# A graph network on one core: edge counts taken from a stage of their own into the edge loop, and a first edge layer in f32 with 128 rows

## The edit

- The count stage is gone. Each of the 208 steps of the edge loop now counts 8 items: VectorE makes their one-hots in two operations, TensorE multiplies them into two PSUM banks (each cleared first by a one-row matmul), ScalarE copies 500 and 400 columns out, VectorE adds the 100 columns shared with the step before, and SyncE stores 900 columns.
- The first layer of the edge network is one f32 matmul of 512 columns. Its 128 rows hold 24 attributes; the other 104 hold ones and meet rows of zero weights. The splitting of the attributes on VectorE and their packing on ScalarE are gone, and a load brings 24 rows of attributes in place of 88.
- The edge weights have one PSUM bank in place of two, the hidden layer one in place of two; the counts have the two that are freed.
- A loop of unread products ahead of the first layer stands in the code with a count of zero (`KEEP = 0`), so none is issued.

The diff, cut to its core:

```diff
-SLOTS = P // WIN
-PITCH = 8 * BANK // SLOTS
-PER_BANK = BANK // PITCH
+PER_BANK = BANK // VW
+SLOTS = 9
 GI = SLOTS - 1
-NGR = -(-(NCH + NWIN - 1) // GI)
+NGR = NG
+NSTG = 4
+KEEP = 0
...
-        WQ = 6 * BANK
+        WQ = 5 * BANK
+        CNT = 6 * BANK
...
+            def store_counts(g, j, first=False):
+                sp.wait_ge(cnt_carried, 1)
+                sp.sem_inc(cnt_carried, -1)
+                if not first:
+                    sp.wait_ge(cnt_stored, 16)
+                    sp.sem_inc(cnt_stored, -16)
+                    sp.sem_inc(stage_free, 1)
                 to, = load_regs(ET.SP, to_row, g, 1, CPITCH - GCOLS)
-                sp.dma_start(c_dram[:, ds(to, GCOLS)], stage_c[:, g % 2, :]).then_inc(cnt_stored, 16)
+                sp.dma_start(c_dram[:, ds(to, GCOLS)], stage_c[:, j, :]).then_inc(cnt_stored, 16)
...
-            for gr in range(NGR):
-                act.wait_ge(hot_used, UNITS * (gr + 1))
...
-                for b in range(8):
-                    a.copy(stage_c[:, gr % 2, b * PER_BANK * VW:(b + 1) * PER_BANK * VW].rearrange("p (n c) -> p n c", c=VW),
...
-            def pack_attrs(gb):
-                act.wait_ge(parts_a, 1)
-                act.sem_inc(parts_a, -1)
-                a.copy(attrs_b[:, gb, :], top_half(attrs_t[0:PA, gb, :])).then_inc(ab_ready, 1)
...
+            def counts_out(j):
+                act.wait_ge(items_in, 1)
+                act.sem_inc(items_in, -1)
+                act.wait_ge(stage_free, 1)
+                act.sem_inc(stage_free, -1)
+                n = PER_BANK * VW
+                a.copy(stage_c[:, j, 0:n], ps[:, CNT:CNT + n]).then_inc(bank_free[0], 1)
+                a.copy(stage_c[:, j, n:GCOLS], ps[:, CNT + BANK:CNT + BANK + GCOLS - n]).then_inc(chain_o, 1)
...
-            def body0(ahead):
+            def body0(ahead, first=False):
                 for j in range(STEPS):
                     silu(j % 2)
-                    pack_attrs(1 - j % 2)
+                    if not first or j:
+                        counts_out((j - 1) % STEPS)
                     if j < ahead:
                         one_hot_nodes((j + 2) % STEPS)
...
+            v.memset(attrs_t[:], 1.0)
...
+            def hots(dst, n, e, g, buf):
+                shape = [P, GI, n // 2, 2]
+                return v.tensor_tensor(pairs(dst[:, buf, :, :]), pairs(iota_b[:, 0:n].unsqueeze(1)).to_broadcast(shape),
+                                       e[:, ds(g * GI, GI), :].unsqueeze(2).to_broadcast(shape), ALU.is_equal)
...
+            def carry_on(at, j):
+                dve.wait_ge(cnt_out, 1)
+                dve.sem_inc(cnt_out, -1)
+                first = stage_c[:, j % NSTG, 0:VW]
+                v.tensor_tensor(first, first, stage_c[:, (j - 1) % NSTG, ds(at, VW)], ALU.add).then_inc(chain_c, 1)
...
-                b = WQ + (j % 2) * BANK
+            def step0(gi, slot, j, make=None, finish=True, chain_on=True, more=True, carry=True):
+                b = WQ
...
-                if make is not None and attrs_too:
-                    attr_rest(j % 2, 1, A_AT[1])
+                if more:
+                    hots_lo(gi + 1, j + 1)
...
-                if make is not None and attrs_too:
-                    attr_rest(j % 2, 2, A_AT[2])
+                if more:
+                    hots_key(gi + 1, j + 1)
...
+                if carry:
+                    carry_on(at, j - 1)
...
+            def count(g, j):
+                at = load_regs(ET.PE, off_row, g * GI, GI, CNT_TOP)
+                pe.wait_ge(hot_ready, 1)
+                pe.sem_inc(hot_ready, -1)
                 for i in range(GI):
...
+                    if i % (PER_BANK - 1) == 0:
+                        b = i // (PER_BANK - 1)
+                        pe.wait_ge(bank_free[b], 1)
+                        pe.sem_inc(bank_free[b], -1)
+                        t.matmul(ps[:, CNT + b * BANK:CNT + b * BANK + VW], zeros_bf[0:1, 0:P], zeros_bf[0:1, 0:VW],
                                  start=True, stop=False, skip_group_check=True)
...
+                    last = t.matmul(ps[:, ds(at[i] + CNT, VW)], lo_c[:, j % 2, i, :], key_c[:, j % 2, i, :],
+                                    start=False, stop=True, skip_group_check=True)
...
-                for s in range(3):
-                    last = t.matmul(ps[:, HID + gb * BANK:HID + (gb + 1) * BANK], w_in3[:, s, :],
-                                    attrs_b[:, gb, :], start=(s == 0), stop=(s == 2))
...
+                for _ in range(KEEP if busy is not None else 0):
+                    t.matmul(ps[:, HID:HID + BANK], ones_bf[:], oh_n[:, busy, :], start=True, stop=True)
+                t.matmul(ps[:, HID:HID + BANK], w_in[:], attrs_t[:, gb, :], start=True, stop=True).then_inc(hid_mm, 1)
...
-            dve.sem_inc(wq_free, 2)
+            dve.sem_inc(wq_free, 1)
...
+            def step_pe(e, j, scatter=True):
+                n = 2 * G if scatter else G
+                tiles = load_regs(ET.PE, t_rows[:].rearrange("p n s g -> p (n s g)"), e * 2 * G, n, NT - 1)
+                edge_weights(j, tiles[:G])
+                hidden((j + 1) % 2, j)
+                count(e, j)
+                if scatter:
+                    scatter0((j - 2) % STEPS, tiles[G:])
```

More of the change, by code:

```diff
@@ L62 @@
 NS3 = 3
-assert NPOS % P == 0 and NBLK * DB >= N and NBLK * BLKC <= CPITCH
+assert NPOS % P == 0 and NPOS >= NCH + NWIN - 1 and NSTG == STEPS and NBLK * DB >= N and NBLK * BLKC <= CPITCH
 def gnn(nc, x, src_rows, dst_rows, ew_rows, attrs, w_rad1, b_rad1, w_rad2, b_rad2, w_sph1, b_sph1, w_sph2, b_sph2,
@@ L291, in gnn @@
         hot_ready = sem("hot_ready")
-        hot_used = sem("hot_used")
+        hot_free = sem("hot_free")
+        items_in = sem("items_in")
+        bank_free = [sem(f"bank_free{i}") for i in range(2)]
+        chain_o = sem("chain_o")
         cnt_out = sem("cnt_out")
+        chain_c = sem("chain_c")
         cnt_carried = sem("cnt_carried")
+        stage_free = sem("stage_free")
         cnt_stored = sem("cnt_stored")
@@ L385, in _ @@
             n = 0
-            for dst, s in (*((w_in[r:r + F8, 0:D], w_rad1) for r in A_AT),
-                           *((w_in[r + F8:r + F, D:2 * D], w_sph1) for r in A_AT),
+            for dst, s in ((w_in[0:F8, 0:D], w_rad1),
+                           (w_in[F8:F, D:2 * D], w_sph1),
                            (b_in[0:D, :], b_rad1.rearrange("(d a) -> d a", a=1)),
@@ L434, in _, with body_in @@
             sp.wait_ge(items_ready, 1)
-            with sp.Fori(0, NB) as it:
+            def body_in(it, store):
                 for hb in range(2):
@@ L443, in _ @@
                         load_attrs(gb, cs[gb * G:gb * G + G])
+                        if store is not None:
+                            store(hb * 2 + gb)
+            body_in(0, None)
+            body_in(1, lambda j: store_counts(j, j, j == 0))
+            with sp.Fori(2, NB) as it:
+                body_in(it, lambda j: store_counts(it * STEPS - STEPS + j, j))
             load_attrs(0, load_regs(ET.SP, c_row, NI, G, NIP - 1))
-            sp.wait_ge(cnt_stored, 16 * NGR)
+            for j in range(STEPS):
+                store_counts(NG - STEPS + j, j)
+            sp.wait_ge(cnt_stored, 16)
             sp.wait_ge(nodes_start, 1)
@@ L604, in one_hot_nodes, with counts_are_out @@
                 a.activation(oh_n[:, j, :], d, ACT.Relu, bias=ones[:, 0:1], scale=-1.0).then_inc(ohn_ready, 1)
-            pack_attrs(0)
             one_hot_nodes(0)
             one_hot_nodes(1)
-            def body0(ahead):
+            def counts_out(j):
[6 more added lines that the diff above has]
+                a.copy(stage_c[:, j, n:GCOLS], ps[:, CNT + BANK:CNT + BANK + GCOLS - n]).then_inc(chain_o, 1)
+            def counts_are_out():
+                act.wait_ge(chain_o, 1)
+                act.sem_inc(chain_o, -1)
+                act.sem_inc(bank_free[1], 1)
+                act.sem_inc(cnt_out, 1)
+            def body0(ahead, first=False):
                 for j in range(STEPS):
                     silu(j % 2)
-                    pack_attrs(1 - j % 2)
+                    if not first or j:
+                        counts_out((j - 1) % STEPS)
                     if j < ahead:
                         one_hot_nodes((j + 2) % STEPS)
-            with act.Fori(0, NB - 1) as it:
+                    if not first or j:
+                        counts_are_out()
+            act.sem_inc(stage_free, NSTG)
+            body0(STEPS, True)
+            with act.Fori(1, NB - 1) as it:
                 body0(STEPS)
             body0(STEPS - 2)
+            counts_out(STEPS - 1)
+            counts_are_out()
             act.sem_inc(edges_done, 1)
@@ L755, in _ @@
             dve.wait_ge(tcrow_mm, 1)
-            v.tensor_copy(t_row[:], ps[0:1, 0:NIP])
+            by_step = ps[0:1, 0:NG * G].rearrange("p (n g) -> p n g", g=G)
+            v.tensor_copy(t_rows[:, :, 0, :], by_step)
+            v.memset(t_rows[:, 0:2, 1, :], 0)
```

(116 more changed lines are left out.)

99 lines of the change are left out of this document (21 added, 78 removed).

## The program it belongs to

```python
w_ij = silu(edge_attr_8 @ W_rad1 + b_rad1) @ W_rad2 + b_rad2
w_ij = w_ij + silu(edge_attr_16 @ W_sph1 + b_sph1) @ W_sph2 + b_sph2
alpha = (q[dst] * w_ij * k[src]).reshape(-1, 8, 8).sum(-1) / sqrt(8) * edge_weight[:, None]
agg = segment_sum(alpha[..., None] * v[src], dst, 3125) / 32
x = layernorm(x + agg)
h = gat_layer(x, src, dst, ...)       # attention: softmax over the edges of each node
h = gat_layer(h, src, dst, ...)
x = layernorm(x + h)
```

## Baseline

| What | Value |
|---|---|
| Median of three runs | 2897.57 us (2895.62 to 2900.46) |
| The profiled execution: its own time, its span | 2900.8 us, 2899.0 us |
| Busy: TensorE, VectorE, ScalarE, GpSimd | 69%, 74%, 54%, 60% |
| Granted TensorE clock, mean over the span | 0.688 of full |
| Clock from 260 to 720, 720 to 1750, 1800 to 2899 us | 0.54, 0.68, 0.80 |
| Edge loop, 900 to 1600 us: steps | 137, so 5.11 us a step |
| The same stretch: VectorE's wait for edge weights | 72.4 us in 95 waits |

### Its profile

How to read it: one execution, slowest core, us unless ns; L and a number is a source line. 1 busy time by engine, 2 the same in 40 slices (tenths; PEclk the granted TensorE clock), 3 DMA queues, 4 the chain that set the end, 5 groups by cost and what they waited for, 6 DMA issues and landing times. The chain is left out here.

```text
span 2899.0 us, 49544 instructions
## 1 busy us (share of the span) xinstructions
PE 2006.8 (69%) x11558; PEld 1162.5 (40%) x11560; DVE 2133.7 (74%) x4538; ACT 1574.0 (54%) x2754; POOL 1729.9 (60%) x1309
## 2 busy tenths in 40 slices
PE   5465566558888889898899863666666736666666
PEld 3233333336666667676677651111111211111112
DVE  4544444438888888888888867888888588888874
ACT  1133333345555555555555423778877647777784
POOL 7588200007777777777777003777777547777774
PEclk6555555557676666667766655888777967878787
DMA  2355444433333333333333251111111201111000
GB/s 57 100 199 209 182 174 167 182 145 111 111 110 110 107 109 110 109 110 108 110 110 110 59 212 47 79 80 80 80 80 73 86 0 80 80 79 80 0 0 11
DMA packets 148480, 293.24 MB, mean 101 GB/s; under 512 B 35082, under 2 KB 112554, under 8 KB 139930
## 3 DMA queue, kind: packets, MB, share of 16 engines
q1 hardware_dynamic: 120250, 234.39, 22.0%
q0 software_dynamic: 28128, 57.66, 7.2%
HBM read 204.08 MB, written 87.86 MB: 101 GB/s over the span
## 5 line engine op out<-in xcount | busy, mean ns | idle before, releaser
L495 POOL DMA_INDIRECT edge_mem<-table,edge_mem x832 | 906.0, 1089 | 610.7 <-DVEq L905 338.7
L536 POOL TENSOR_TENSOR node_mem<-node_mem 128x896 f32<-128x896 f32 x350 | 726.4, 2086 | 197.8 <-ACT node_mem L629 142.7
L1064 DVE SCALAR_TENSOR_TENSOR node_mem<-ps,edge_mem 128x448 f32<-128x448 f32 x700 | 409.5, 621 | 165.2 <-ACT ps L638 109.0
L638 ACT ACTIVATE ps<-node_mem 128x448 f32<-128x448 f32 x700 | 435.9, 623 | 167.9 <-POOL node_mem L536 93.3
L629 ACT ACTIVATE node_mem<-node_mem 128x448 f32<-128x448 f32 x700 | 458.0, 655 | 0.0
L1039 DVE SCALAR_TENSOR_TENSOR ps<-edge_mem,node_mem,ps 128x448 f32<-128x448 f32 x672 | 416.7, 686 | 0.0
L1336 PE MATMUL ps<-node_mem 128*64 128x448 f32 x700 | 288.1, 697 | 179.4 <-DVE node_mem L1064 140.1
L1336 PE MATMUL ps<-node_mem,x 128*64 128x448 f32 x700 | 281.1, 686 | 175.0 <-DVE node_mem L1064 134.2
L1246 PE MATMUL ps<-edge_mem,node_mem 128*128 x2496 | 303.4, 225 | 91.9 <-PEq L1239 86.4
L1217 PE MATMUL ps<-node_mem 128*128 128x100 bf16 x1612 | 248.2, 274 | 161.9 <-issue 155.7
L568 ACT COPY edge_mem<-ps 128x400 f32<-128x400 f32 x416 | 169.9, 533 | 336.8 <-PE ps L1217 336.8
(11 more groups left out here) (223 smaller groups left out, 2570.2 us busy)
## 6 DMA issues: line engine op xcount, KB each, us to landing
c_dram<-edge_mem SPq DMA_DIRECT2D x52, 1600.0 KB, 5.7
edge_mem<-c_dram SPq DMA_DIRECT2D x14, 5600.0 KB, 15.9
node_mem<-attrs SPq DMA_DIRECT2D x836, 44.0 KB
node_mem<-ds_dram SPq DMA_DIRECT2D x104, 256.0 KB
edge_mem<-table,edge_mem POOLq DMA_INDIRECT x832
table<-edge_mem SPq DMA_DIRECT2D x5, 320.0 KB, 3.9
x<-x SPq DMA_DIRECT2D x1, 768.0 KB
out<-edge_mem SPq DMA_DIRECT2D x1, 768.0 KB
```

The source lines that it names most:

```text
L495: g.indirect_dma_start(ring[:, i % RING, :], None, table, bass.IndirectOffsetOnAxis(src_e[:, i:i + 1], 0)).then_inc(g_sem[q % 4], 16)
L536: g.tensor_tensor(t_s[:, k % 3, :, :], t_s[:, k % 3, :, :], n_s[:, bb % 2, :, :], ALU.subtract).then_inc(sub_done, 1)
L638: a.activation(e_ps(k)[:, h, :], t_s[:, k % 3, h, :], ACT.Exp, bias=as02[:, h, hi:hi + 1], scale=0.8).then_inc(exp_done, 1)
L1064: v.scalar_tensor_tensor(by_win(p_s[:, k % 2, h, :]), by_win(e_ps(k)[:, h, :]), BIG, cblk[bb % NS3][:, :, hi, :], ALU.min, ALU.mult).then_ ...
```

## A guess before measuring

VectorE and TensorE bound the edge loop in turn, TensorE after the change: 5.8 us a step, 1206 us, is 143 us more against 440 us less for the count stage, giving 2600 us, between 2480 and 2770.

## Timing with the edit

The kernel now needs 1.4% less time.

The changed kernel takes 2858.52 us (median of four runs, 2848.07 to 2861.84) beside 2899.02 us before: a ratio of 0.9855, 95% interval 0.9827 to 0.9883. It is shorter by 40 us or 1.4%, a seventh of the 298 us that were forecast. That is clear of the noise but under 2%, the mark from which a change is counted as faster here, so it counts as no change, the outcome that the prediction gave 0.02.

The account below looks back on a forecast made before the run.

Parts of the forecast that it names:

- The stage that goes: Count stage ahead of the edge loop: its removal saves 440 us, 52 groups at 8.46 us.
- The step that failed: Edge loop: TensorE goes from about 3.7 to about 5.5 us at full clock and becomes the limit; 5.8 us a step.
- issue that a faster clock may not shorten: Edge loop: most of the counting matmuls' 0.25 us each at half clock; 1.7 us estimated for all ten at full clock.
- The clock: Edge loop: a busier TensorE should hold the full clock more often, with some stretches at half clock; 5.8 us a step.
- The first layer: Edge loop, TensorE: one f32 product of 512 columns in two passes, about 0.94 us at the attention stage's clock.
- VectorE's saving from the splitting: Edge loop: VectorE loses two subtractions of 0.689 us, gains 1.02 us of one-hots and a short addition; about 4.9 us.
- The way to the other side: Edge loop: clock stays at half, TensorE needs about 9 us a step, kernel near 3270 us; slower had chance 0.10.
- the ten products of the counts: Edge loop, TensorE: 8 counting matmuls with two clearings added to each step, estimated at 1.7 us at full clock.

## Looking back

### Why the prediction was wrong

**Main cause of the measured outcome.** The change removed 507 us of a stage and added 467 us to the edge loop, whose step of 4 items went from 5.13 to 7.39 us where 5.8 was forecast. TensorE sets that step, with two limits that lie close together. One is the array, the matmuls themselves: below 0.70 of the clock, where 98 of the 126 steps between 660 and 1600 us ran, it is busy in all but 0.41 of 7.55 us. The other is TensorE's own stream of register loads, register operations and semaphores, which the clock does not shorten: from 0.70 to 0.95 of the clock it pauses 0.05 us in a step of 6.98 us, and at full clock not at all. With the stream cut by 2.3 us (the counts written to fixed places, without a register load) the steps at the low clock stayed at 7.48 us and those at 0.70 to 0.95 fell to 6.17 us; the kernel took 2793.56 us, 65 us less than the change. With three bf16 products added that nothing reads, the clock rose from 0.58 to 0.78, steps at full clock still took 7.07 us, and the kernel took 2943.78 us, 85 us more. Neither limit lifted alone gives much.

**The stage that goes.** The prediction took 440 us for the count stage, 52 groups at 8.46 us, from 156 matmuls in 40 us and 33 matmuls to a group. The loop started 507.0 us earlier (from 638.9 to 131.9 us), so this term was too small by 67 us, in favour of the change. The count of matmuls was misread: a group has 31 counting matmuls and 8 that clear a bank, 39 in all, which gives 10.0 us a group and 520 us. The clearing ones in the trace of the kernel before, 416 in 52 groups:

```profile
L1215 PE MATMUL ps<-node_mem x416: 235/262/263, 119.5 to 617.9; 1*128 1x100 bf16 x139
```

**The step that failed: the price of TensorE's work at full clock.** The prediction read 3.75 us busy of a 5 us window as all that TensorE needs at full clock, added the new matmuls and got 5.5 us, 5.8 with some stretches at half clock. (Its terms as printed, 3.7 - 1.23 + 0.94 + 1.7, add to 5.1; 5.5 comes out with the 0.81 us that the three old products take at full clock. The window is not a step either: at full clock a step before took 4.38 us, and the stream paused for 0.17 us of it.) That counts the array alone. The stream needed 4.2 us a step before and 6.4 to 6.9 us after, for the load of offsets at its shortest or at its mean. Added were that load (1.17 us at its mean), eight register operations of 0.127 us and four semaphores of 0.15 us. Measured steps at full clock took 7.11 us (two steps) in the change, and 7.07 and 7.04 us with three bf16 products or one f32 product more for the array, each without a pause in the stream. With eight further semaphore instructions in it (1.2 us, no matmul) the step went to 7.98 us at the low clock and 7.88 us at the higher one, again without a pause: the stream alone sets it there. The prediction did name "issue that a faster clock may not shorten", but only inside the price of the count matmuls, and it did not count the register load. The Trainium skill's page "Trainium Kernel Development and Optimization" (Performance Expectations) calls matmul busy time a bad metric for how close a kernel is to roofline, because matmuls are pipelined. This trace agrees that it misleads, for another reason: in a window at full clock with three unread products added, TensorE's array was 5.59 of 7.00 us busy while its stream set the pace.

**The clock.** The prediction said that a busier TensorE would hold the full clock more often. TensorE became busier, 94% in place of 88%, and the clock in the loop fell from 0.69 to 0.58. In the count stage of the kernel before it stood at 0.50 with TensorE 58% busy (240 to 280 us). So in these rows a higher busy share did not go with a higher clock. With the first layer on its 24 rows alone, without the 104 rows of ones, the clock stood at 0.50 throughout and the kernel took 2903.50 us, ratio 1.0022 to the kernel before. The 104 rows that meet zero weights are worth 45 us, all that the change gained. The prediction does not mention these rows. The clock was the smaller part of the miss: even at full clock a step takes 7.0 to 7.1 us, not 5.5.

**The first layer.** It was priced at 0.94 us from the attention stage, where the clock is 0.80. In the loop it measured 1.91 us a step, and 1.96 us at half clock against 1.28 us for the three bf16 products that it replaced. With three bf16 products of the upper halves in its place the kernel took 2765.65 us, 93 us less. VectorE's saving from the splitting bought nothing here, because VectorE no longer set the step: it waits 3.2 us in each.

**The way to the other side** in the prediction was a clock stuck at half with about 9 us a step and 3270 us. The clock is close to that, 0.58, but the price was too high: a step with the clock at 0.50 throughout measured 7.59 us. The twelve query products take 1.65 to 1.69 us at either clock after the change, so a lower clock does not double them, and the ten products of the counts take only 1.14 us at half clock, where 1.7 was put down for full clock.

**What stays open.** With both edits at once, counts at fixed places and three unread products, the kernel took 2836.77 us, 7.25 us a step; at full clock its steps took 6.19 us, more than the 5.4 to 5.8 us foreseen, with 0.67 us of idle array ahead of the queries in the step shown. What decides when the clock is granted was not settled. Nor was why the load of eight offsets takes anything from 0.59 to 1.51 us.

### What to carry to other kernels

Price a matmul with a register address twice: once on the array, at both clocks, and once in TensorE's instruction stream, where register loads, register operations and semaphores add up to a step of their own, which here was 7.0 to 7.1 us at full clock, with more work for the array or without. Before moving work into a loop, look for the engine whose row is full at the low clock; here the array was all but full at 5.2 us a step, and the matmuls that were added showed there in full (5.21 to 7.53 us). And do not price a clock that the new work is hoped to bring.

### What the runs showed of the hardware

- TensorE's stream does not speed up with the array. Register operations ahead of matmuls follow one another after 0.124 us at the least, and semaphore instructions after 0.150 us, both in the loop at 0.50 throughout (first layer on 24 rows) and in the loop at 0.78 (three unread products). The Trainium skill's page "TensorE: Matmul & The Clock Gate" (Wait — 56ns, not 53.3ns?) says that the sequencer runs at one rate whatever the array does; the trace agrees.
- The stream can only run a little ahead. With the counts at fixed places its third register operation for the scatter went out when 14 matmuls had still to start, in each of 113 steps, after a wait of 2.1 us on the mean. So the load of tile numbers (0.65 us) and the semaphores behind the scatter come when the array has little left to do, and the array idles ahead of the queries (0.67 us at full clock with three unread products added as well).
- An unread f32 product of 512 columns raised the granted clock from 0.58 to 0.72, three unread bf16 products to 0.78, and the filled rows from 0.50 to 0.58. Neither kind of unread product was worth its time, the kernel took 2943.78 and 3071.82 us with them; with the filled rows it takes 45 us less than with 24.
